# Adding two probability tiles of each chunk on VectorE and their sum on GpSimd

**Trace summary.** The page is one execution under the profiler, slowest core; times in us unless marked ns, Lnnn a source line. Parts: engine busy times, 40 slices in busy tenths (PEclk is TensorE's granted clock), DMA queues, the critical chain, the costliest instruction groups (busy, mean ns, idle before and its releaser), DMA issues. The chain is left out here.

```text
span 658.6 us, 6910 instructions; the slowest of 8 cores (653.2 to 658.6 us)
## 1 busy us (share of the span) xinstructions
PE 565.0 (86%) x2302; PEld 277.2 (42%) x2302; DVE 437.6 (66%) x814; ACT 280.4 (43%) x462; POOL 332.9 (51%) x158
## 2 busy tenths in 40 slices
PE   1757899798799879869987996999998997999885
PEld 0434453343354334324433542444334454544453
DVE  7658579679269647926973792664127768888475
ACT  2545444344334424533442443343443312788621
POOL 9300858759567846855785776676961200000000
PEclk9957999899989979998997999899997899999999
DMA  8092811820740271073017106200000000000000
GB/s 215 36 204 92 190 65 43 188 77 1 168 127 1 49 175 65 0 158 112 1 33 159 65 0 145 48 1 1 1 0 0 1 0 1 0 1 1 1 1 16
DMA packets 15957, 40.27 MB, mean 61 GB/s; under 512 B 3617, under 2 KB 6049, under 8 KB 15922
## 3 DMA queue, kind: packets, MB, share of 16 engines
q1 hardware_dynamic: 15922, 39.83, 24.2%
HBM read 6.20 MB, written 0.26 MB: 10 GB/s over the span
## 5 line engine op out<-in xcount | busy, mean ns | idle before, releaser
L575 POOL TENSOR_TENSOR prob_sum<-prob_sum,probs 128x1024 f32<-128x1024 f32 x92 | 245.2, 2666 | 85.8 <-ACT probs L649 79.7
L649 ACT ACTIVATE probs<-ps_s 128x512 f32<-128x512 f32 x256 | 146.5, 597 | 188.3 <-PE ps_s L829 185.2
L721 DVE TENSOR_REDUCE maxima<-ps_p 128x1 f32<-128x512 f32 x224 | 146.6, 683 | 117.8 <-PE ps_p L868 116.4
L837 PE MATMUL ps_o<-probs,v_tm 128*64 128x512 f32 x512 | 143.2, 639 | 0.0
L868 PE MATMUL ps_p<-k_hi_lo,q_hi_twice 128*128 128x512 f32 x224 | 101.4, 467 | 29.3 <-issue 22.9
L828 PE MATMUL ps_s<-q_hi_twice,k_hi_lo 128*128 128x512 f32 x256 | 115.8, 452 | 6.1 <-DMA q_lo_shift<-shift_fm 3.1
L829 PE MATMUL ps_s<-q_lo_shift,k_hi_one 128*128 128x512 f32 x256 | 104.4, 408 | 0.0
L828 PEld LDWEIGHTS ps_s<-q_hi_twice,k_hi_lo 128*128 128x128 f32 x256 | 50.7, 198 | 85.4 <-ACT probs L649 68.9
L868 PEld LDWEIGHTS ps_p<-k_hi_lo,q_hi_twice 128*128 128x128 f32 x224 | 43.0, 197 | 89.9 <-issue 67.3
L575 POOL TENSOR_TENSOR prob_sum<-probs 128x1024 f32<-128x1024 f32 x16 | 38.8, 2422 | 69.1 <-ACT probs L649 69.1
L1703 POOL TENSOR_TENSOR rest_fm<-h_fm_e,x_fm 128x256 f32<-128x256 f32 x2 | 1.4, 724 | 129.4 <-DVE h_fm_e L1732 129.4
(11 more groups left out here) (274 smaller groups left out, 637.0 us busy)
## 6 DMA issues: line engine op xcount, KB each, us to landing
swapped<-rot SPq DMA_DIRECT2D x30, 256.0 KB, 2.4
q_hi_twice<-swapped SPq DMA_DIRECT2D x28, 256.0 KB, 4.4
k_hi_lo<-rot SPq DMA_DIRECT2D x16, 256.0 KB, 5.9
q_lo_shift<-rot SPq DMA_DIRECT2D x16, 256.0 KB, 7.0
k_hi_lo<-swapped SPq DMA_DIRECT2D x14, 256.0 KB, 5.4
k_hi_one<-swapped SPq DMA_DIRECT2D x14, 256.0 KB, 7.4
q_hi_twice<-q_hi_twice SPq DMA_DIRECT2D x4, 256.0 KB, 4.1
x_tm<-in_x SPq DMA_DIRECT2D x2, 256.0 KB, 2.8
```

The source lines that it names most:

```text
L575: pool.tensor_tensor(prob_sum[c][:], first[:], probs[u % 4][:], ALU.add).then_inc(added, 1)
L649: act.activation(probs[u % 4][:, h], ps_s[:, i % BANKS], ACT.Exp, scale=DH ** -0.5).then_inc(exp_done, 1)
L721: dve.tensor_reduce(maxima[:, c, j:j + 1], ps_p[:, bank], AX.X, ALU.max).then_inc(prep_read[bank], 1)
L837: last = pe.matmul(ps_o[own[h], :], t.v_tm[:, k], probs[u % 4][:, h], start=(k == 0), stop=(k == TT - 1))
```

**Timings so far.**

| what | value |
|---|---|
| time, median of 3 runs | 660.51 us (659.76 to 662.27) |
| the profiled execution | 660.43 us, span of the slowest core 658.6 us |
| spans of the 8 cores | 653.2 to 658.6 us |
| TensorE (PE) busy | 565.0 us, 86% |
| VectorE (DVE) busy | 437.6 us, 66% |
| GpSimd (POOL) busy | 332.9 us, 51% |
| ScalarE (ACT) busy | 280.4 us, 43% |

**Reference program.**

```python
h = layer_norm(x) * ln_scale + ln_bias            # x: (4, 1024, 128)
q, k, v = up(h @ w_down_q.T), up(h @ w_down_kv.T), up(h @ w_down_kv.T)   # 16 heads of 64
q, k = rope(q), rope(k)
scores = einsum("bhqd,bhkd->bhqk", q, k) * scale
attn = softmax(scores, axis=-1)                   # the denominator: sum over k of exp(score - shift)
out = einsum("bhqk,bhkd->bhqd", attn, v)
out = out.transpose(0, 2, 1, 3).reshape(b, s, H * DH) @ w_out.T + residual
```

**Modification.** VectorE adds tiles 4 and 5 of a chunk into `pair_sum`, the buffer `h_fm`, which nothing reads after the projections. GpSimd skips its addition for tile 4 and at tile 5 adds `pair_sum`, so it makes 6 additions a chunk. VectorE's addition is appended to its list at slot 19 for the first chunk of a pair and at slot 43 for the second. ScalarE waits for `pair_added` in place of `added` before it writes the buffers of these tiles again. The last chunk of all is left as it was.

```diff
@@ class Step
+            if 2 * n + i < 2 * PAIRS - 1 and n >= 0:
+                self.vector.setdefault(PAIR_AT[i], []).append(("pair_add", 2 * n + i))
...
+def added_with(k):
+
+    return k - (k >= PAIR_TILES[1])
...
+ADDS, PAIR_TILES, PAIR_AT = 6, (4, 5), (19, 43)
...
+    pair_sum = t.h_fm[:].rearrange("p (h q) -> p h q", h=2)
+    pair_added = sem("b_pair_added")
...
@@ gpsimd
                     u = c * TT + k
-                    pool.wait_ge(exp_done, 2 * (UNITS * n + u + 1))
+                    if k == PAIR_TILES[0]:
+                        scales(n, u)
+                        continue
+                    if k == PAIR_TILES[1]:
+                        pool.wait_ge(pair_added, 2 * n + c + 1)
+                        second = pair_sum
+                    else:
+                        pool.wait_ge(exp_done, 2 * (UNITS * n + u + 1))
+                        second = probs[u % 4][:]
                     if k > 1:
-                        pool.wait_ge(added, 7 * (2 * n + c) + k - 1)
+                        pool.wait_ge(added, ADDS * (2 * n + c) + added_with(k) - 1)
...
-                    pool.tensor_tensor(prob_sum[c][:], first[:], probs[u % 4][:], ALU.add).then_inc(added, 1)
...
+                    pool.tensor_tensor(prob_sum[c][:], first[:], second, ALU.add).then_inc(added, 1)
+                    scales(n, u)
@@ scalar
-                    act.wait_ge(added, 7 * (before // TT) + max(before % TT, 1))
+                    chunk, tile = divmod(before, TT)
+                    if tile in PAIR_TILES and chunk < 2 * PAIRS - 1:
+                        act.wait_ge(pair_added, chunk + 1)
+                    else:
+                        act.wait_ge(added, ADDS * chunk + added_with(max(tile, 1)))
@@ vector
+        def pair_add(chunk):
+            u = chunk * TT + PAIR_TILES[1]
+            dve.wait_ge(exp_done, 2 * (u + 1))
+            if chunk > 0:
+                dve.wait_ge(added, ADDS * (chunk - 1) + added_with(PAIR_TILES[1]))
+            dve.tensor_tensor(pair_sum, probs[(u - 1) % 4][:], probs[u % 4][:], ALU.add).then_inc(pair_added, 1)
```

More of the change, by code:

```diff
@@ L190, in project_inputs @@
     n_tm = t.n_tm = sb("n_tm", [P, TT, D])
-    h_fm = sb("h_fm", [P, S])
+    h_fm = t.h_fm = sb("h_fm", [P, S])
     wd = sb("wd", [P, 2, P])
@@ L357, in __init__ @@
                 self.vector.setdefault(3 * (UNITS - TT + k) + 2, []).append(("add_late", k))
-        self.act, self.vector = ({k: [x for x in v if x[0] in ("normalise", "add_y", "add_late") or x[1] < PAIRS] for k, v in w.items()}
+        self.act, self.vector = ({k: [x for x in v if x[0] in ("normalise", "add_y", "add_late", "pair_add") or x[1] < PAIRS] for k, v in w.items()}
                                  for w in (self.act, self.vector))
@@ L560, in scale, with scales @@
             pool.tensor_tensor(o_norm[:], o_raw[:], recip[:], ALU.mult).then_inc(norm_done, 1)
+        def scales(n, u):
+            for i in range(2):
+                if n >= 1 - i and u == SCALE_AT[i]:
+                    scale(2 * n - 1 + i)
         for n in range(PAIRS):
@@ L574, in gpsimd @@
                     first = probs[(u - 1) % 4] if k == 1 else prob_sum[c]
-                    pool.tensor_tensor(prob_sum[c][:], first[:], probs[u % 4][:], ALU.add).then_inc(added, 1)
-                    for i in range(2):
-                        if n >= 1 - i and u == SCALE_AT[i]:
-                            scale(2 * n - 1 + i)
+                    pool.tensor_tensor(prob_sum[c][:], first[:], second, ALU.add).then_inc(added, 1)
+                    scales(n, u)
     def scalar(act):
@@ L766, in add_late @@
             dve.tensor_tensor(prob_sum[0][:], first[:], probs[u % 4][:], ALU.add).then_inc(late_added, 1)
-        parts = {"add_late": add_late, "sin": rope_sin, "cos": rope_cos, "add": rope_add, "lo": lo, "normalise": normalise, "add_y": add_y}
+        parts = {"pair_add": pair_add, "add_late": add_late, "sin": rope_sin, "cos": rope_cos, "add": rope_add, "lo": lo, "normalise": normalise, "add_y": add_y}
         for o in range(2):
@@ L848, in sums @@
                     pe.matmul(ps_x[own[h], :], ones[:], prob_sum[0][:, h], start=True, stop=False)
-            pe.wait_ge(added, 7 * c + (LAST_SUMMED if last_chunk else 7))
+            pe.wait_ge(added, ADDS * c + (LAST_SUMMED if last_chunk else ADDS))
             for h in range(2):
```

**Estimate beforehand.** The prediction took TensorE in the attention stage as the bound, stopping for ScalarE and operand transfers. To 660.5 us it added 6 us for first chunks in five middle pairs and nothing elsewhere: 666.5 us, range 659 to 673 us.

**Outcome.** Change in run time: +1.2%.

The changed kernel took 669.14 us (median; 667.89 to 669.52) against 660.32 us before (four runs of each). It is slower by 8.8 us; the ratio, estimated over the runs, is 1.0125, with a 95% interval of 1.010 to 1.015.

A forecast was written before the change was run, and what follows sets the result against it.

The forecast's parts named there:

- TensorE sets the pace and stops for ScalarE and the transfers, and a lighter GpSimd has little of its own to give back: Attention stage: ScalarE lost 37.4 us waiting on VectorE's rope sum but 1.1 us on GpSimd's additions, so little gain there.
- The second chunk's addition costs nothing, since VectorE idles behind it: Slot 43, next to the low halves: VectorE idles 12.68 us behind them while TensorE waits for transfers; nothing expected.
- The first chunk's addition costs 1.2 us in each of five middle pairs: 1.8 us less 0.6 us of contention: Slot 19, ahead of cosine products and rope sums: a longer path in five middle pairs, 6 us in all.
- The other side: Fewer GpSimd additions shorten VectorE's operations, saving 0.8 us in each of five pairs plus 1.1 us: about 655.5 us; faster, 0.13.

**Why the prediction was right in its total and wrong in two of its terms.**

The forecast was 666.5 us, slower, in a range of 659 to 673 us; the kernel took 669.14 us. The direction and the range hold, but the sum came out by two misses that cancel.

**The main cause.** The addition in the first chunk of each pair costs about 20 us, and the one in the second chunk gives back about 12 us. With the first chunks alone changed the kernel took 680.6 us against 660.4 us, a loss of 20.2 us. The gain is taken from the kernel before with one GpSimd addition of each second chunk held back, which took 648.4 us, 12.0 us less. The difference is 8.2 us; 8.8 us were measured. With the second chunks alone changed the gain is less well measured: 646.5 and 655.8 us in two runs, of which the first would make the difference 6.3 us.

**"TensorE sets the pace and stops for ScalarE and the transfers, and a lighter GpSimd has little of its own to give back."** This step was wrong. It was read from the 1.1 us that ScalarE waited for GpSimd. TensorE stopped for a third thing: it waited 9.5 us, in seven places, for the 128x16 operation of VectorE that makes the shift rows. And GpSimd held up that operation, which no line of waits shows, as it is inside VectorE's duration. In the trace before, the operation took 2.03 us and ended at 280.79 us, as GpSimd's run of additions did at 280.77 us; with no GpSimd addition running it took 0.17 us. Two lines in the kernel before, which only keep GpSimd from adding at that moment, took it from 660.4 to 648.4 us.

The Trainium skill, in SBUF — State Buffer, section "SBUF: two separate sides", calls the interfaces that the two engines share "an **exclusive lock**, not a bandwidth split", taken for a whole instruction by the one that starts first, a VectorE operation with two inputs in SBUF against a GpSimd one that reads SBUF being such a case. The trace agrees: 2.03 us against 0.17 us, with ends 0.02 us apart.

**"The second chunk's addition costs nothing, since VectorE idles behind it."** As a cost this was right: its 1.2 us, and a TensorE wait of 2.57 us for GpSimd that came with it, lie beside transfers that keep TensorE from the matmuls for the next row maxima: from the shift rows to the first of these it is 12.7 us in the fourth pair, in every kernel of the study. What the step didn't ask is what GpSimd does while it waits for that addition: nothing, just when the shift rows are made. The term was 0 and measured some -12 us.

**"The first chunk's addition costs 1.2 us in each of five middle pairs: 1.8 us less 0.6 us of contention."** The pairs were right: the second to sixth grew by 1.6 to 2.0 us each, the seventh, which has no rope work there, by nothing, and the first by 0.7 us. But these are growths after the second chunks' gain. The size was wrong: 20.2 us with the first chunks alone, against the forecast 6 us. The path was VectorE's rope sums, for which ScalarE waits; that wait didn't grow (35.4 us against 37.4 us), while TensorE's wait for GpSimd's sums grew from 1.7 to 30.1 us. Three parts were left out.
- GpSimd now sits idle, up to 11.7 us, until VectorE's list comes to the addition; then it has three additions in a row, and they end at 271.93 us where TensorE wants the sums 2.8 us sooner.
- The contention didn't fall by 0.6 us in this place. GpSimd's first addition in that row starts when VectorE's new one ends, so the cosine product just behind took 3.03 us in place of 1.61 us. The six rope operations of the fourth pair, each with two operands, took 11.8 us together against 10.2 us. Over the whole trace they took 75.4 us against 76.3 us: what the missing GpSimd additions gave back in one place came back in another.
- TensorE's granted clock fell. Behind its wait of 2.8 us for the sums it ran at 1.2 GHz for 3.4 us or more in 27 of 32 places (pairs three to six on 8 cores, from the copy of the first chunk's output to the next shift rows), where before it ran at 2.4 GHz in all of them. The estimate for this from the lengths of these stretches is 2.4 to 3.2 us of the changed kernel's time.

With the first chunks' addition cut to 16 columns, these parts remain, and they cost 10.4 us (670.8 against 660.4 us); no run parts them from each other. VectorE's full addition of 1.2 us then adds 9.8 us over the run (680.6 against 670.8 us), of which some is a difference of the clock in the program behind the attention.

The parts overlap: in the changed kernel as a whole, cutting VectorE's addition to 16 columns saved 5.3 us, not 9.8 us. Which of the waits around the first chunk's sums ends last in each pair wasn't parted further.

**The other side.** The rival was that one GpSimd addition less shortens VectorE's operations enough to come out at about 655.5 us (660.5 less 4.0 and 1.1 us is 655.4 us). Its mechanism was the real one for the second chunks, at another operation than the ones it named: the short one that makes the shift rows, and not the rope products. For the first chunks it failed, with a loss of 20.2 us. That the total lay within 2.6 us of the forecast is luck: two misses, of some +14 and -12 us, cancelled.

**What to carry to other kernels.**

Where VectorE and GpSimd both work with two operands from the on-chip memory, look for short VectorE operations with long durations: in this case an operation of 16 columns that took 2 us was mostly a wait, though the profile counts it as busy. Moving work to the other engine moves the moments at which the two block each other, so try first to hold GpSimd back for the one short operation that others wait for. An operand that comes from an engine with a fixed list comes when the list gets there: count from that point what the consumer still has to do, and not only how long the new operation is. A new wait of TensorE can also cost more than its length: look at the granted clock in the stretch behind it.

**What was not expected of the hardware.**

- A VectorE operation of 128x16 took 2.03 to 2.05 us behind a GpSimd addition in four pairs of the trace before, and 0.94 to 1.63 us in the other three; in the changed kernel it took 0.16 to 0.17 us in six of seven places. The numbers behind "x7:" are the shortest, the median and the longest in ns, first before, then after:

```profile
L753 DVE TENSOR_TENSOR shift_tm<-maxima x7: 944/2032/2046, 101.0 to 449.6; 128x16 f32<-128x16 f32 x7
```

```profile
L778 DVE TENSOR_TENSOR shift_tm<-maxima x7: 160/169/931, 102.0 to 461.0; 128x16 f32<-128x16 f32 x7
```

- With work waiting on both engines, they took turns, one instruction each: in the changed kernel GpSimd's addition ended at 265.32 us, the cosine product, begun at 263.38 us, ended at 266.41 us, and GpSimd's next two additions, begun at 265.47 us, took 6.46 us where two alone took 4.86 us.
- Behind waits of TensorE of 2.8 us the granted clock fell from 2.4 to 1.2 GHz, for 3.4 us in the fourth pair shown above. On two cores of one execution the same stretch took 15.36 us at a granted clock of 1.00 and 17.09 us at 0.81.
- Held back until the shift rows were made, GpSimd's additions delayed the low halves of the rope on VectorE: two of them took 6.30 us in place of 2.34 us. It cost nothing that shows: from the shift rows to the next pair's first maxima matmul it was 12.7 us in the fourth pair and 14.2 us in the fifth, as in the kernel before.
